# Attention weights divided on GpSimd and transposed, contexts behind the gathers, output projection at the end of a step

### What is the reference?

```python
scores = (jnp.einsum('bhld,bhlkd->bhlk', q_c, k_c) + jnp.einsum('bhld,blkd->bhlk', q_r, key_r)) * scale
attn = jax.nn.softmax(scores.astype(jnp.float32), axis=-1).astype(v.dtype)
out = jnp.einsum('bhlk,bhlkd->bhld', attn, v)
out = out.transpose(0, 2, 1, 3).reshape(B_, L_, N_HEAD * D_HEAD)
return out @ W_out
```

### What does the change do?

GpSimd multiplies the weights P (two blocks of 208 columns, or 96 for the first pairs of a sequence) by the reciprocals in place, and TensorE transposes them. In a stage the contexts come after the gathers on TensorE, and ScalarE copies the gathers' high parts ahead of the contexts; at the first gather of a step it waits for the contexts that still read that buffer. The output projection goes from behind the first gather to the end of stage 0. The order of the ring's tasks is unchanged.

```diff
-            def divisors(i, p):
+            def divide(i, p):
                 u = PAIRS_B * i + p
+                w = SPAN if p in far_pairs(i) else HEAD_KEYS
                 pool.wait_ge(inverted, u + 1)
-                if u >= 2:
-                    pool.wait_ge(a_filled, A_AT[("PT", *step_place(u - 2))] + 1)
-                pool.tensor_tensor(diag[u % 2][:, :, :], ident.unsqueeze(1).broadcast_to([128, 2, 128]),
-                                   small[u % 2][:, 3, :].unsqueeze(2).broadcast_to([128, 2, 128]),
-                                   ALU.mult).then_inc(diag_ready, 1)
+                pool.tensor_tensor(P[u % 2][:, :, 0:w], P[u % 2][:, :, 0:w],
+                                   small[u % 2][:, 3, :].unsqueeze(2).broadcast_to([128, 2, w]),
+                                   ALU.mult).then_inc(divided, 1)
...
@@ ScalarE
                     if i >= 0 and p < 4:
                         exps(i, p)
+                    if 0 <= n < NT and p in chunks(n):
+                        if p == chunks(n)[0] and n >= 2:
+                            act.wait_ge(a_filled, A_AT[("ctx", n - 2, PAIRS_B - 1)] + 1)
+                        high_parts(n, p)
                     for tile, pair in attended(i, p):
                         context_out(tile, pair)
-                    if 0 <= n < NT and p in chunks(n):
-                        high_parts(n, p)
...
@@ TensorE
             def weights_turned(i, p):
-                pe.wait_ge(diag_ready, u + 1)
+                pe.wait_ge(divided, u + 1)
...
                 for k in range(2):
-                    last = pe.matmul(o[0:w, 128 * k:128 * k + 128], P[u % 2][:, k, 0:w], diag[u % 2][:, k, :],
-                                     start=True, stop=True)
+                    last = pe.transpose(o[0:w, 128 * k:128 * k + 128], P[u % 2][:, k, 0:w], ident)
                 if far:
                     for k in range(2):
-                        last = pe.matmul(o[:, 256 + 128 * k:384 + 128 * k], P[u % 2][:, k, WIN:SPAN],
-                                         diag[u % 2][:, k, :], start=True, stop=True)
+                        last = pe.transpose(o[:, 256 + 128 * k:384 + 128 * k], P[u % 2][:, k, WIN:SPAN], ident)
...
                         scores(i, p)
+                    if 0 <= n < NT and p in chunks(n):
+                        gather(n, p)
                     for tile, pair in attended(i, p):
                         attend(tile, pair)
-                    if 0 <= n < NT and p in chunks(n):
-                        gather(n, p)
-                    if i >= 1 and p == 0:
-                        out(i - 1)
...
                         gathered_turned(tile, chunk)
+                    if i >= 1 and p == 0:
+                        out(i - 1)
```

More of the change, by code:

```diff
@@ L612, in attn_loop @@
         QT = sb("QT", [96, 128, HEADS], F32)
-        diag = [sb(f"diag{i}", [128, 2, 128], F32) for i in range(2)]
         P = [sb(f"P{i}", [128, 2, SPAN], F32) for i in range(2)]
@@ L635, in attn_loop @@
         inverted = sem("inverted")
-        diag_ready = sem("diag_ready")
+        divided = sem("divided")
         vlink = sem("vlink")
@@ L741, in _ @@
                     if i >= 0 and p < 4:
-                        divisors(i, p)
+                        divide(i, p)
                     if n < NT and p in chunks(n):
@@ L927, in invert @@
                 if u >= 2:
-                    dve.wait_ge(diag_ready, u - 1)
+                    dve.wait_ge(divided, u - 1)
                 dve.reciprocal(small[u % 2][:, 3, :], small[u % 2][:, 2, :]).then_inc(inverted, 1)
```

### Where does the old version spend its time?

One profiled execution on the slowest core, in us unless ns is written; L12 is line 12 of the kernel. 1 busy time (PEld: TensorE's weight loads), 2 busy tenths in 40 slices (PEclk: granted clock), 3 DMA queues, 4 the chain that ended last, 5 costly groups with the idle time before them and its releaser, 6 DMA issues. The chain is left out here.

```text
span 1263.0 us, 27076 instructions
## 1 busy us (share of the span) xinstructions
PE 1122.3 (89%) x8783; PEld 919.8 (73%) x8783; DVE 1021.3 (81%) x2056; ACT 683.5 (54%) x1701; POOL 521.9 (41%) x902
## 2 busy tenths in 40 slices
PE   3799999999765799998998899889967899999997
PEld 3688888888543677777886678778956688888885
DVE  5699999999568788998747788996227799999997
ACT  2455555555482665555556666555555455555554
POOL 2133334333002765546645566667513133332321
PEclk9899999999765899999999999999996999999999
DMA  2477767775122210111111111110001776767763
GB/s 53 102 147 158 151 143 144 154 156 114 44 75 63 70 28 23 42 42 42 26 36 48 42 42 42 35 34 18 9 11 24 152 157 148 148 142 154 154 145 83
DMA packets 90586, 107.42 MB, mean 85 GB/s; under 512 B 58048, under 2 KB 73600, under 8 KB 82304
## 3 DMA queue, kind: packets, MB, share of 16 engines
q1 hardware_dynamic: 90496, 106.23, 38.0%
HBM read 101.59 MB, written 4.60 MB: 84 GB/s over the span
## 5 line engine op out<-in xcount | busy, mean ns | idle before, releaser
L260 ACT ACTIVATE silu_f<-bank 128x512 f32<-128x512 f32 x264 | 158.2, 599 | 248.8 <-PE bank L401 248.8
L192 POOL CAST whi_f<-raw_f 128x256 fp32r<-128x256 f32 (+1 forms) x132 | 77.5, 587 | 358.9 <-issue 268.1
L399 PE MATMUL bank<-xhi_f,whi_f 128*128 128x512 f32 x528 | 211.0, 400 | 1.6 <-issue 1.5
L401 PE MATMUL bank<-xhi_f,wlo_f 128*128 128x512 f32 x528 | 210.4, 399 | 0.0
L400 PE MATMUL bank<-xlo_f,whi_f 128*128 128x512 f32 x528 | 209.6, 397 | 0.0
L348 DVE TENSOR_TENSOR act_f<-gated_f,mask_f 128x512 f32<-128x512 f32 x256 | 183.4, 716 | 30.8 <-DMA mask_f<-mask_dram_f 15.5
L353 DVE TENSOR_TENSOR alo_f<-act_f,ahi_f 128x512 fp32r<-128x512 f32 x264 | 197.3, 747 | 0.4
L338 DVE TENSOR_TENSOR gated_f<-silu_f,bank 128x512 f32<-128x512 f32 x256 | 174.4, 681 | 4.8 <-PE bank L401 1.3
L269 ACT ACTIVATE ahi_f<-act_f 128x512 fp32r<-128x512 f32 x264 | 164.9, 625 | 21.7 <-DVE act_f L348 18.3
L905 DVE TENSOR_SCALAR hot<-idxb,keyno 128x1024 f16<-128x1024 f16 x256 | 143.6, 604 | 0.1
L1037 PE MATMUL bank<-ctab,hot 128*128 128x128 f16 x2048 | 130.1, 224 | 11.5 <-DVE G L947 8.6
(11 more groups left out here) (195 smaller groups left out, 2021.5 us busy)
## 6 DMA issues: line engine op xcount, KB each, us to landing
mask_f<-mask_dram_f SPq DMA_DIRECT2D x128, 512.0 KB, 6.2
idxb<-idx_dram SPq DMA_DIRECT2D x60, 256.0 KB, 3.8
raw_f<-n_ffn_expert_gate_k_dram SPq DMA_DIRECT2D x64, 64.0 KB, 5.8
raw_f<-in_ffn_expert_up_k_dram SPq DMA_DIRECT2D x64, 64.0 KB, 5.5
raw_f<-n_ffn_expert_down_k_dram SPq DMA_DIRECT2D x64, 64.0 KB, 5.2
muq_dram<-qsp SPq DMA_DIRECT2D x4, 512.0 KB, 3.5
muq<-muq_dram SPq DMA_DIRECT2D x16, 128.0 KB, 2.2
cwin<-cpad SPq DMA_DIRECT2D x80, 16.0 KB, 1.8
```

The source lines that it names most:

```text
L260: act_e.activation(silu[m % 2][:, :], gate_ps[m % 2][:, :], ACT.Silu).then_inc(silu_done, 1)
L399: pe.matmul(out, whi[slot][:, i, :], hi, start=first, stop=False)
L401: return pe.matmul(out, wlo[slot][:, i, :], hi, start=False, stop=last)
```

### How long did it take before?

| what | value |
|---|---|
| time, median of 3 (lowest to highest) | 1269.47 us (1264.49 to 1274.5) |
| profiled execution: its own time / span | 1264.74 us / 1263.0 us |
| PE busy, whole span | 1122.3 us (89%) |
| DVE, ACT, POOL busy | 1021.3 (81%), 683.5 (54%), 521.9 (41%) |
| making the diagonals, L734 POOL, 128x256, x64 | 41.6 us busy, mean 651 ns |
| PE waits for those diagonals in 400 to 920 us | 6.5 us in all, 8 times, longest 2.1 |
| PE waits at the contexts (L1080) for the weights' eviction, 400 to 920 us | 12.2 us, 13 times, longest 1.4 |
| PE waits at the output projection (L1100) for the contexts' eviction, 400 to 920 us | 3.3 us, 4 times, longest 1.5 |

### What was predicted before the run?

The prediction took TensorE to set the attention loop's pace. Transposes -27, product +3, projection waits +10, VectorE's later add +2 and earlier high parts -3 summed to -15 us, to 1254 us, range 1239 to 1269.

### Did it help?

Change in run time: +0.48%.

The changed kernel took 1275.72 us (median of 7 runs, 1271.72 to 1277.88) against 1268.1 us of the kernel before in the same comparison: ratio 1.0048, interval 1.003 to 1.0066. It is slower by about 6 us. The profiled execution has a span of 1273.5 us against 1263.0 us; 8.2 us of the 10.5 us lie between the first and the last addition of an output tile (453.32 to 942.21 us before, 454.97 to 952.07 us after), that is in the attention loop. The two profiles stand further apart than the medians, since the profile before is one of that kernel's fastest executions, with a mean granted clock of 0.949 where others of the same kernel have 0.936 to 0.950.

A forecast was written before the change was run, and what follows sets the result against it.

The forecast's parts named there:

- What shortens TensorE's queue should show almost in full.: Attention loop: TensorE, busy 106.78 of 120 us, sets the pace, so savings there show until a wait takes its place.
- The size of the transposes' saving: Turning of the weights on TensorE: 0.43 us saved on 60 of 64 pairs, half on four, 27 us.
- GpSimd's longer product costs 3 us.: Product of 416 columns for 256, 0.65 to 1.0 us, mostly hidden; 0.35 us added for about ten pairs.
- The new order, forecast to cost 12 us and to give back 3: Stage 0: 10 us of output projection waits, 2 us for VectorE's add; earlier high parts may give back 3 us.
- VectorE's later first add: Stage 0: the add comes later by the projection's wait, but VectorE has other work on both sides; 2 us.
- The strongest way to end slower: Late stage 0 add delays VectorE's chain; nearly every pair waits for GpSimd, 22 us, projections 20 us: 1284 us; slower 0.1.
- the give-back: Earlier high parts for VectorE under the new order may give back 3 us.

### Why was the prediction wrong?

Forecast were 1254 us (1239 to 1269), 15 us faster. Measured were 1275.72 us, 6 us slower than the kernel before, ratio 1.0048. Two terms of the sum failed. The transposes were to give 27 us and gave about 2, which is most of the miss; GpSimd's product was to cost 3 us and cost 12.7, which is what makes the kernel slower.

*"What shortens TensorE's queue should show almost in full."* This step failed, and it carried the sum. TensorE was busy for 106.78 of 120 us, and I read that as a pace that every saving shortens. With the division already paid on GpSimd, exchanging the float32 matmuls for transposes brought 2.2 us (ratio 1.01 to 1.0083, intervals overlapping), not 27. Two things took the rest in about equal parts, by the profiles of the two kernels. At fixed points of each step TensorE hands over to the other engines and waits for what they deliver, and a saving just ahead of such a point is waited away: its idle time in the loop grew by 10.7 us. And its granted clock fell, from 0.97 to 0.93 over the loop: its work on the weights shrank by 27.9 us, but all its other work, which was the same, took 12.8 us longer. What made the clock fall, the longer waits or the transposes themselves, was not isolated by a run.

*The size of the transposes' saving was right.* A saving of 0.43 us per pair was estimated, and where nothing waits a pair falls from about 0.90 to between 0.43 and 0.47 us. In the whole change it stays in stages 1 and 2 of a step (-5.1 and -7.0 us over 14 steps). In stage 3, where the weights of the third pair are turned, it is overtaken by waits (+3.9 us in place of -6.6): TensorE waits there 9.4 us for GpSimd's product where it waited 1.5 us for the diagonals. In stage 4 it is lost too (+3.5 in place of -6.6, and +4.1 for the queries and index scores before it); there the scores that come next need ScalarE's copies of the queries.

*"GpSimd's longer product costs 3 us."* Its length was estimated well, 1.0 us for 0.9 measured. Its price was not: paid by itself, with matmuls as costly as before and the old order, it took 12.7 us (ratio 1.01, 1.0076 to 1.0125). This is the main cause of the kernel's being slower. I had asked only whether TensorE waits for it, and that wait was indeed small: 9.1 us between 400 and 960 us with the product alone, 6.5 before. Two other things were left out. The product starts right behind VectorE's reciprocal, and after 20 of the loop's 59 reciprocals VectorE goes on with one-hot tiles, which GpSimd's work slows: in one place two of them took 1.22 us beside the diagonal and 1.49 us beside the product, 0.88 us with GpSimd idle. Over the loop that is 4.9 us of VectorE's time with the product alone and 8.3 us in the whole change. And the granted clock was lower, 0.938 for 0.943 in the mean of the executions, worth about 4 us by the correlation given below. These are estimates that may overlap; how the 12.7 us split was not isolated by a run. In the whole change TensorE's wait for the product was longer, 16.6 us, and there the new order has its part, as with the diagonals kept it alone raised that wait to 10.3 us.

*The new order, forecast to cost 12 us and to give back 3.* Alone it cost 8.4 us (ratio 1.0066), so the size was near. It did what was said: ScalarE waits for the last contexts before it may copy the gather, 19.7 us in all, and the output projection waits 0.60 us a step. A third gather buffer, which takes the first wait away, brought about 4 us back (ratio 1.0015 for 1.0048, intervals overlapping). The 2 us for VectorE's later first add are isolated by no run; VectorE waited 37.4 us for ScalarE's high parts in the whole change and 44.1 before. What was missed is that the order's cost doesn't come on top of the others: with the division and the transposes but the old order the ratio is 1.0083, with the new order 1.0048. That the new order even gains 4.4 us there is not shown, since the intervals overlap and the medians are alike (1275.71 and 1275.72 us). It would fit that TensorE's waits for the weights' copies ahead of the contexts were 19.5 us with the old order and 8.0 with the new.

*The clock was left out.* TensorE's granted clock over the loop went from 0.99 to 0.96 in the two profiles; full speed is 2.4 GHz, and in the stretches that make the difference it was 1.2 GHz. Half-speed time in the loop grew from 14 to 42 us. One such drop followed a wait of 2.8 us for GpSimd, and the stage behind it took 9.7 us, 7.5 where the clock held. The Trainium skill, in TensorE: Matmul & The Clock Gate, section HAM oscillation — how this bites in real kernels, tells of a kernel in which TensorE is throttled over its waits, so that the work behind them starts cold; in this place the trace agrees. Over 59 executions of eight kernels, each compared within its own kernel, 0.01 of mean clock goes with 7.5 us; the change lost 0.010 to 0.012. So some 8 us go with the clock, an estimate from a correlation, and they are part of the losses above and not a further one. Filling TensorE's waits with surplus work raised the clock from 0.933 to 0.941 but cost more than it gave (1281.43 us), so the clock's price in the whole isn't isolated.

*The strongest way to end slower* named VectorE's late chain and 22 us for the product, by nearly every pair waiting for it. The product did turn out to be the larger cost, but TensorE waited for it 19 times and not 64. That VectorE's pace ate the saving was tested and fell: with its picks cut to 128 columns, so that other keys are picked, the kernel without the change took 1236.38 us and with it 1245.76, so the change still lost 9 us.

The sum as the runs have it: product +12.7, transposes -2.2, order on top -4.4, together +6.1 us, for a forecast of 3, -27 and +9 (with the give-back). Only the first of the three is larger than its uncertainty.

### What carries over to other kernels?

An engine that is busy 90% of the time isn't one that every saving shortens: for each place where work is taken out, look at what the next instruction behind it waits for. In this loop half of the stages that turn weights lost their saving. Look at the granted clock as well: where the weights took 27.9 us less of TensorE, the work that was left took 12.8 us more. And price an operation moved to GpSimd by what VectorE does at that moment, too, and not only by who waits for its result (9.1 us of waits for 6.5 here); one run with the cost paid and the gain withheld (12.7 us here) would have told before the rest was built.

### What did the runs show of the hardware?

A product of 416 columns on GpSimd lengthens VectorE's float16 one-hot tiles that run beside it. In the timeline of the changed kernel, VectorE first without and then with GpSimd beside it:

```profile
604.63 0.88 DVE L905 TENSOR_SCALAR hot<-idxb,keyno 128x1024 f16<-128x1024 f16 x2
605.81 0.17 DVE L929 RECIPROCAL small<-small 128x2 f32<-128x2 f32 x1
605.89 1.49 DVE L905 TENSOR_SCALAR hot<-idxb,keyno 128x1024 f16<-128x1024 f16 x2
606.12 0.98 POOL L732 TENSOR_TENSOR P<-P,small 128x416 f32<-128x416 f32 x1 [2.35 <-DVE small L929]
```

In the kernel before, the same pair of tiles beside a diagonal of 256 columns:

```profile
598.79 1.22 DVE L905 TENSOR_SCALAR hot<-idxb,keyno 128x1024 f16<-128x1024 f16 x2
599.00 0.72 POOL L734 TENSOR_TENSOR diag<-ident,small 128x256 f32<-128x256 f32 x1 [2.94 <-issue]
```

The two tiles grow by 0.61 us beside 0.98 us of GpSimd, and by 0.34 us beside 0.72 us. The Trainium skill, in SBUF — State Buffer, section Who interferes with whom, states that VectorE's `tensor_scalar` can use the pair of ports that it shares with GpSimd, and that whoever comes first holds it for the whole instruction. The rows agree that the two disturb each other; the growth is less than GpSimd's instruction, which would fit a tile that was already under way when the product began.

A float32 transpose of 128 columns is one instruction of TensorE and a float32 matmul two: from the start of a pair's four to the next group it is 0.43 to 0.47 us as transposes and about 0.90 us as matmuls. At the lower clock the same eight small matmuls took 0.65 us for 0.42, and eight transposes of keys 1.89 us for 1.04.

With a pair's matmuls exchanged for transposes and nothing else changed, the mean granted clock of the executions was 0.922 in place of 0.938, and TensorE's half-speed time in the loop 66 us in place of 34.
